# Weight units a step ahead in four slots, channel-first x and context by DMA, routing of two pairs at a time

### Which function is being tuned?

```
gate = sigmoid(x @ gate_w.T + gate_b)                 # 1: gated exclusive scan with a fixed decay per channel
h[t] = sum_{i<t} decay^(t-1-i) * (x[i] @ B_w.T @ C_w.T)
x = ln(x + gate * h)
A = softmax(Sim(x, ctx));  hq = A @ ctx               # 2: attention on the context, both ways
hc = softmax(max_j Sim) @ x
x = ln(x + concat(x, hq, x*hq, x*hc) @ W_qv + b_qv)
top2 of (x @ router_w.T + bias), softmax weights      # 3: 8 experts, 2 a row, and a shared expert
x = ln(x + sum_k w_k * expert_k(x) + shared(x)),  expert(x) = (silu(x@w1) * (x@w3)) @ w2
```

### What does the change do?

- Four weight slots in place of two. Units 0 and 1 are requested ahead of the steps, and step i requests units 2i+4 and 2i+5 after the GpSimd work that frees their slots.
- The host hands over channel-first copies of x and of the context (`xT`, `cT`). Two DMAs a step load them; eight transposes and two copies from PSUM a step are gone, and 512 KB of loads a step are new.
- The biases of the gate and of the closing product are each one matmul of 512 columns a pair, not two of 256.
- The router's logits stay per pair; what follows them is done in odd steps for two pairs. The scatter of a pair moves one step back, and a row buffer is one of four, not three.
- The softmax's scaling on VectorE is two products with a per-partition scalar, not one with a broadcast operand.

```diff
-        stage = a.ring(2, H)
+        stage = a.ring(4, H)
 # SyncE
+            for u in range(2):
+                sp.dma_start(stage[u], wunits[u]).then_inc(w_in[u], 16)
             for i in STEPS:
-                    for u in range(2 * i, min(2 * i + 2, UNITS)):
-                        wait(sp, wlo_s, u - 1)
-                        sp.dma_start(stage[u % 2], wunits[u]).then_inc(w_in[u % 2], 16)
+                if real(i) and real(i + 2):
+                    sp.wait_ge(gate_mm, i + 1)
+                    load_xT(i + 2)
+                if real(i + 1) and i + 1 >= 2:
+                    sp.wait_ge(sim_mm, i)
+                    load_cT(i + 1)
...
+                for u in range(2 * i + 4, min(2 * i + 6, UNITS)):
+                    wait(sp, wlo_s, u - 3)
+                    sp.dma_start(stage[u % 4], wunits[u]).then_inc(w_in[u % 4], 16)
 # GpSimd
-            for i in range(-1, NP + 4):
-                a, c, e = i, i - 2, i - 4
+            for i in range(-1, NP + 5):
+                a, c, e = i, i - 2, i - 5
                 if real(e):
-                    pool.wait_ge(posr_s, e + 1)
+                    pool.wait_ge(posr_s, e // 2 + 1)
 # ScalarE
-                    s_.copy(xT_sb, xT_ps).then_inc(xT_s, 1)
...
-                    s_.copy(cT_sb[n % 2], cT_ps).then_inc(cT_s, 1)
 # VectorE
-                    v.tensor_tensor(two(aexp), two(aexp), rinv[:, :].unsqueeze(2).to_broadcast([P, 2, P]), ALU.mult) \
-                        .then_inc(anorm_s, 1)
+                    for s in range(2):
+                        last = v.tensor_scalar(two(aexp)[:, s, :], two(aexp)[:, s, :], rinv[:, s:s + 1], None, ALU.mult)
+                    last.then_inc(anorm_s, 1)
...
+                if real(d) and d % 2:
+                    h = d // 2
 # TensorE
+                def bias(dst, which):
+                    mm(two(dst), ones_b[0:3, :], bias_b[:, which, :].unsqueeze(1).to_broadcast([3, 2, D]), start=True, stop=False)
...
-                    mm(o, ones_b[0:3, :], bias_b[:, 1, :], start=True, stop=False)
...
-                        last = mm(gate_ps[:, s, :], ones_b[0:3, :], bias_b[:, 0, :], start=False, stop=True)
...
-                if real(n):
...
-                    pair_tr(xT_ps, x_sb[n % 3]).then_inc(xT_mm, 1)
...
-                    wait(pe, x2T_s, d + 1)
...
-                    pair_tr(cT_ps, c_sb[n % 4]).then_inc(cT_mm, 1)
...
+                if a >= 0 and real(a + 1):
+                    pe.wait_ge(th_s, a + 1)
+                    bias(bank(2), 0)
```

More of the change, by code:

```diff
@@ L70, in two, with build @@
     return ap.rearrange("p (s n) -> p s n", s=2)
-def build(nc, x, ctxt, Bw, CwT, gwT, gate_b, log_decay, w_sim, b_sim, W_qv, b_qv, rwT, ebias, wunits,
+def build(nc, x, ctxt, xT, cT, Bw, CwT, gwT, gate_b, log_decay, w_sim, b_sim, W_qv, b_qv, rwT, ebias, wunits,
           c_ident, c_tri, c_iota8, c_iotap, c_jrow, c_ereg, c_third, out, xs, ys, x2d, x2Td):
@@ L88, in bank @@
             return ps[:, i * 512:(i + n) * 512]
-        xT_ps, x1T_ps = bank(0), bank(0)
-        cT_ps, x2T_ps = bank(1), bank(1).bitcast(F16)
+        x1T_ps = bank(0)
+        x2T_ps = bank(1).bitcast(F16)
         gate_ps = bank(2).rearrange("p (s n) -> p s n", s=2)
-        pc_ps, hc_ps = bank(2)[:, 0:2], bank(2)[:, 8:12]
         bp_ps = bank(3).rearrange("p (s n) -> p s n", s=2)
         lg_ps = bank(3)[:, 0:2 * E].rearrange("p (s e) -> p s e", s=2)
-        rank_ps = bank(3)[:, 32:32 + 2 * E].rearrange("p (s e) -> p s e", s=2)
-        total_ps = bank(3)[:, 64:64 + E]
+        rank_ps = bank(3)[:, 32:32 + 4 * E].rearrange("p (s e) -> p s e", s=4)
+        total_ps = bank(3)[:, 96:96 + E]
         cum_ps, hqT_ps = bank(4), bank(4)
@@ L101, in build @@
         s_ps = bank(5)[:, 2 * P:2 * P + 2]
+        pc_ps, hc_ps = bank(5)[:, 2 * P + 8:2 * P + 10], bank(5)[:, 2 * P + 16:2 * P + 20]
         aT_ps = bank(6)[:, 0:2 * P]
@@ L132, in build @@
         zero = sb("zero", [P, 2])
-        place0 = sb("place0", [P, 2], U32)
+        place0 = sb("place0", [P, 4], U32)
         decay = sb("decay", [P, 3, DC])
@@ L136, in build @@
         pad_place = padrow[:, :, D].bitcast(U32)
-        top2 = sb("top2", [P, NSEQ, TOPK])
+        top2 = sb("top2", [P, NSEQ, 8])
         count = sb("count", [P, E])
@@ L158, in build @@
         lg = sb("lg", [P, 2, E])
[L159 to L167, removed]
+        i8 = sb("i8", [P, 4, 8], U32)
+        idxf = sb("idxf", [P, 4, TOPK])
+        oh = sb("oh", [P, 4, TOPK, E])
+        ohb = sb("ohb", [P, 4, E], BF16)
+        place = sb("place", [P, 4, E])
+        pm = sb("pm", [P, 4, TOPK, E])
+        posf = sb("posf", [P, 4 * TOPK])
+        posr = sb("posr", [P, 2, 4 * TOPK], U32)
         cnt_i = sb("cnt_i", [1, E], I32)
@@ L181, in build @@
         dest = sb("dest", [P, TU, 2], U32)
-        AREA = 23200
+        AREA = 22750
         area = sb("area", [P, AREA])
@@ L188, in build @@
         c_sb = a.ring(4, W2)
-        xT_sb = a.take(W2)
+        xT_sb = a.ring(2, W2)
         cT_sb = a.ring(2, W2)
@@ L205, in build @@
         Wqv_sb = a.take(4 * DC * D).rearrange("p (c n) -> p c n", c=4 * DC)
-        stage = a.ring(2, H)
+        stage = a.ring(4, H)
         x2 = a.ring(2, W2)
-        xrow = [a.take(2 * XW).rearrange("p (s n) -> p s n", s=2) for _ in range(3)]
+        xrow4 = [a.take(4 * XW).rearrange("p (s n) -> p s n", s=4) for _ in range(2)]
+        xrow = [xrow4[k // 2][:, k % 2 * 2:k % 2 * 2 + 2, :] for k in range(4)]
         x2T = [a.take(W2).bitcast(F16) for _ in range(2)]
@@ L243, in build @@
         c_in = [sem(f"c_in{i}") for i in range(4)]
-        w_in = [sem(f"w_in{i}") for i in range(2)]
+        xT_in = [sem(f"xT_in{i}") for i in range(2)]
+        cT_in = [sem(f"cT_in{i}") for i in range(2)]
+        w_in = [sem(f"w_in{i}") for i in range(4)]
         x2_out = [sem(f"x2_out{i}") for i in range(2)]
         x2T_out = [sem(f"x2T_out{i}") for i in range(2)]
-        row_out = [sem(f"row_out{i}") for i in range(3)]
+        row_out = [sem(f"row_out{i}") for i in range(4)]
         spare_out, pad_out = sems("spare_out pad_out")
@@ L259, in build @@
         wsc_s, whi_s, wlo_s = sems("wsc_s whi_s wlo_s")
[L261 to L264, removed]
+        bp_mm, gate_mm, x2T_mm, sim_mm, cum_mm, lg_mm, aT_mm, rank_mm, qv_mm, hq_mm, pc_mm, x1T_mm, hc_mm = sems(
+            "bp_mm gate_mm x2T_mm sim_mm cum_mm lg_mm aT_mm rank_mm qv_mm hq_mm pc_mm x1T_mm hc_mm")
+        th_s, x2T_s, aexp_s, aT_s, verow_s, x1_s, hqT_s, x1T_s, x2_s, xhi_s, qT_s = sems(
+            "th_s x2T_s aexp_s aT_s verow_s x1_s hqT_s x1T_s x2_s xhi_s qT_s")
         bpw_s, nsmax_s, vcol_s, gated_s, rinv_s, anorm_s, bn1_s, mv1_s, lg_s, m8_s, i8_s, idx_s, oh_s, ohb_s, xmeta_s = sems(
@@ L332, in load_c, with load_xT, load_cT @@
                 load(c_sb[p % 4], ctxt, p).then_inc(c_in[p % 4], 16)
+            def load_xT(p):
+                sp.dma_start(xT_sb[p % 2], xT[p]).then_inc(xT_in[p % 2], 16)
+            def load_cT(p):
+                sp.dma_start(cT_sb[p % 2], cT[p]).then_inc(cT_in[p % 2], 16)
             sp.dma_start(ident[:, :], c_ident).then_inc(k1_in, 16)
-            load_x(0)
-            load_c(0)
+            load_xT(0)
             for dst, src in [(Bw_sb, Bw), (CwT_sb, CwT), (gm[:, :, 0:D], gwT.rearrange("(c p) n -> p c n", p=P)),
@@ L347, in _ @@
                 sp.dma_start(dst, src).then_inc(k2_in, 16)
+            load_x(0)
+            load_cT(0)
+            load_c(0)
+            load_xT(1)
             load_x(1)
+            load_cT(1)
             load_c(1)
@@ L368, in _ @@
                     load_x(i + 3)
+                for u in range(2 * i + 4, min(2 * i + 6, UNITS)):
+                    wait(sp, wlo_s, u - 3)
+                    sp.dma_start(stage[u % 4], wunits[u]).then_inc(w_in[u % 4], 16)
+                if i >= 0 and real(i + 3):
                     wait(sp, hq_mm, i)
@@ L399, in _ @@
             sp.wait_ge(cnti_s, 1)
-            for i in range(3):
-                sp.wait_ge(row_out[i], 64 * len(range(i, NP, 3)))
+            for i in range(4):
+                sp.wait_ge(row_out[i], 64 * (NP // 4))
             for e in range(E):
@@ L476, in _ @@
                             pool.indirect_dma_start(
-                                out=xs[:, :], out_offset=bass.IndirectOffsetOnAxis(ap=posr[:, e % 2, n:n + 1], axis=0),
-                                in_=xrow[e % 3][:, s, :], in_offset=None).then_inc(row_out[e % 3], 16)
+                                out=xs[:, :], out_offset=bass.IndirectOffsetOnAxis(ap=posr[:, e // 2 % 2, e % 2 * 4 + n:e % 2 * 4 + n + 1], axis=0),
+                                in_=xrow[e % 4][:, s, :], in_offset=None).then_inc(row_out[e % 4], 16)
                 if i >= 0 and 2 * i < UNITS:
@@ L482, in _ @@
                     pool.wait_ge(gated_s, a + 1)
+                    pool.wait_ge(x_in[a % 3], 16 * turn(a, 3) + 16)
                     wait(pool, x1_s, a)
@@ L490, in _ @@
                     pool.wait_ge(xhi_s, c + 1)
```

(133 more changed lines are left out.)

5 lines of the change are left out of this document (2 added, 3 removed).

### What did one profiled run look like?

One profiled execution on the slowest core, in us unless ns is written; L12 is line 12 of the kernel. 1 busy time (PEld: TensorE's weight loads), 2 busy tenths in 40 slices (PEclk: granted clock), 3 DMA queues, 4 the chain that ended last, 5 costly groups with the idle time before them and its releaser, 6 DMA issues.

```text
span 1555.6 us, 35564 instructions
## 1 busy us (share of the span) xinstructions
PE 1452.7 (93%) x11942; PEld 1243.8 (80%) x11943; DVE 838.2 (54%) x2128; ACT 719.3 (46%) x1200; POOL 613.7 (39%) x883
## 2 busy tenths in 40 slices
PE   2899999999999999689999999999999997999995
PEld 1677777777777787578888888888888886888885
DVE  3355655555555656254544544444445444777777
ACT  1455555566655545224444444444444442444443
POOL 0346656666666545411222222222222222444444
PEclk9799999999999999799999999999999999999998
DMA  5223333333333321131122221221221213555553
GB/s 151 62 96 110 116 110 116 122 113 113 115 117 110 103 76 59 66 122 53 59 68 60 62 68 54 68 65 56 68 64 58 68 57 133 171 170 170 170 170 116
DMA packets 110164, 151.65 MB, mean 97 GB/s; under 512 B 12908, under 2 KB 78066, under 8 KB 110066
## 3 DMA queue, kind: packets, MB, share of 16 engines
q1 hardware_dynamic: 88306, 106.19, 23.0%
q0 software_dynamic: 13056, 35.80, 6.3%
q10 hardware_dynamic: 8704, 8.39, 1.5%
HBM read 85.15 MB, written 65.18 MB: 97 GB/s over the span
## 4 chain that ended last, share of the span: by engine, by line
PE 57%; POOL 22%; issue 16%; DVE 2%; DMA 1%; ACT 1%; SPq 1%; POOLq 0%; DVEq 0%
PE ps L1104 35%; PE ps L1168 12%; POOL expert_rows L476 7%; PE ps L1122 5%; POOL wall L466 3%; POOL nrm L448 3%; POOL area L484 2%; POOL area L492 2%; PE ps L1155 2%; POOL nrm L452 1%; POOL nrm L450 1%; POOL nrm L445 1%; PE ps L997 1%; PE ps L1002 0%; DMA area<-in_wunits 0%
## 5 line engine op out<-in xcount | busy, mean ns | idle before, releaser
L1104 PE MATMUL ps<-area,wall 128*128 128x256 f16 x4992 | 579.5, 274 | 10.5 <-DVE area L869 6.9
L1104 PEld LDWEIGHTS ps<-area,wall 128*128 (+1 forms) x4992 | 486.7, 98 | 70.3 <-issue 11.2
L1168 PE MATMUL ps<-wall,area 128*128 x1728 | 200.5, 273 | 4.0 <-issue 2.8
L914 DVE SCALAR_TENSOR_TENSOR area<-area,ps 128x1024 f32<-128x1024 f32 x72 | 87.9, 1221 | 202.5 <-ACT area L644 202.4
L1168 PEld LDWEIGHTS ps<-wall,area 128*128 128x128 f16 x1728 | 167.6, 98 | 28.0 <-issue 8.9
L502 POOL TENSOR_TENSOR dest<-second,area 128x2 uint32<-128x2 uint32 x72 | 13.9, 194 | 407.1 <-ACT area L640 366.2
L507 POOL DMA_INDIRECT expert_out<-area,dest x144 | 140.0, 972 | 82.9 <-POOL dest L502 52.2
L636 ACT CAST area<-area 128x1024 f16<-128x1024 f32 x72 | 75.3, 1046 | 174.4 <-DVE area L908 174.4
L476 POOL DMA_INDIRECT expert_rows<-area,posr x128 | 126.3, 986 | 36.4 <-issue 35.6
L644 ACT ACTIVATE area<-ps 128x1024 f32<-128x1024 f32 x72 | 73.7, 1024 | 143.6 <-PE ps L1104 143.6
L911 DVE TENSOR_TENSOR area<-area 128x1024 f16<-128x1024 f32 x72 | 88.2, 1226 | 81.3 <-ACT area L636 81.3
(11 more groups left out here) (170 smaller groups left out, 2497.0 us busy)
## 6 DMA issues: line engine op xcount, KB each, us to landing
area<-expert_rows SPq DMA_DIRECT2D x72, 258.0 KB, 2.7
area<-expert_out SPq DMA_DIRECT2D x64, 256.0 KB, 4.0
area<-in_wunits SPq DMA_DIRECT2D x54, 256.0 KB, 2.8
area<-in_x SPq DMA_DIRECT2D x32, 256.0 KB, 2.8
area<-in_ctxt SPq DMA_DIRECT2D x32, 256.0 KB, 2.7
x_rows<-area SPq DMA_DIRECT2D x32, 256.0 KB, 2.1
x_cols<-area SPq DMA_DIRECT2D x32, 256.0 KB
area<-x_cols SPq DMA_DIRECT2D x32, 256.0 KB, 2.7
```

The lines of the kernel that those rows point to most:

```text
L914: v.scalar_tensor_tensor(out=tthg, in0=tthg, scalar=1.0, in1=g_ps, op0=ALU.add, op1=ALU.mult).then_inc(thg_s, 1)
L1104: last = mm(acc_ps[:, hch * TR:(hch + 1) * TR], wunit(e, w * DC + ch, pw, hch * P, (hch + 1) * P), xT[:, at:at + TR], start=ch == 0 and k ...
L1168: last = mm(ty_ps[:, h, :], thT[c.slot(2)][:, pa, at:at + P], wdown(ec, hch, pw), start=hch == 0 and k == 0, stop=hch == HC - 1 and k == 2)
```

### How long did it take before?

| | |
|---|---|
| median of three runs | 1558.47 us (1556.93 to 1558.97) |
| the profiled execution: time, span | 1557.44 us, 1555.6 us |
| busy, share of the span: TensorE, VectorE, ScalarE, GpSimd | 93%, 54%, 46%, 39% |
| chain that ended last: TensorE, GpSimd, issue | 57%, 22%, 16% |
| mean DMA traffic | 97 GB/s |

### Did it help?

Faster: a run takes 2.7% less time than it did.

The changed kernel takes 1516.98 us (median of four runs, 1512.1 to 1518.59) against 1558.51 us, a ratio of 0.973 with a 95% interval of 0.9707 to 0.9754: 41.5 us faster. The profiled execution took 1512.1 us, its span is 1510.3 us, 45.3 us less than before.

What follows compares the result with a forecast made beforehand. TensorE was taken to set the front part's pace, with GpSimd's loop close behind at 16.1 us a step. Weight steps 61 us, steps without weights 3 us and the start 4 us gave 68 us: 1490 us, range 1474 to 1514 us.

Steps and rivals of the forecast that it cites:

- That the kernel gets faster, and where: Front part, where TensorE sets the pace: 1490 us predicted, chance of faster 0.94; tile loop and closing part stay.
- the wait for the context's PSUM bank: Front-part weight steps: context's transposes stand 0.99 us for the bank ScalarE's late copy frees; should go with units a step ahead.
- the weights' cost: Front part: weights cost 1.5 us a step, 18.35 against 16.86 us, through ScalarE's 1.97 us wait for a unit.
- GpSimd's loop: Four scatters of 0.97 us, through both stages' norms back to TensorE: about 15.8 us, so a step was taken as 16.1 us.
- The floor of a step without weights: Front part before the change: a step after the last unit takes 16.86 us, from 585.66 to 602.52.
- TensorE's floor after the change: Front-part step bounded by TensorE alone: about 15.8 us, with 0.9 us from eight transposes and perhaps 0.2 us from bias and ranking products.
- The start, put at 4 us: Start of the kernel: two units come early and eight transposes fall away, perhaps 4 us gained.
- The last scatters, 5 us later: End of the front part: last scatters end some 5 us later, behind the first shared-expert products, and should cost nothing.

Runs made afterwards that it cites:

- the weight part: Kernel before with only four weight slots and units 2i+4 and 2i+5 requested in step i behind the load of x: 1534.13 us, ratio 0.9852.

### Why was the prediction wrong?

The change makes the kernel faster by 41.5 us because a step of the front part lost 1.4 us of matmuls: 17.81 us fell to 16.40 us in steps without weights, where TensorE waited for nothing before or after. It is not faster by more because the cost of the weights, 0.94 us a step before and 0.84 us after, went from one wait into another. The forecast was 68 us, nearly all of it from a step with weights that was to fall by 2.25 us to 16.1 us; it fell by 1.51 us to 17.24 us.

- **That the kernel gets faster, and where:** right. In the trace TensorE ends the front part and begins the shared expert 45.5 us sooner, and the profile's whole gain is 45.3 us.
- **That the wait for the context's PSUM bank goes once units come a step ahead:** right. Applied by itself to the kernel before, the weight part brought weight steps from 18.75 to 17.81 us and the kernel from 1557.76 to 1534.13 us.
- **That with this wait the weights' cost goes, but for 0.3 us of GpSimd's loop:** this is the step that failed. With the eight transposes gone TensorE reaches the softmax sooner, and VectorE's scaling of it isn't done: it ends 0.29 us after two GpSimd operations in a row, the weight operation and the addition of x, 3.11 us after it began, and TensorE stands 0.6 us. The prediction priced GpSimd as a loop with a pace of its own; it never asked what VectorE can do while GpSimd runs. The rows to ask it from were there: before, the same scaling of 256 columns took 0.42 us at its shortest and 1.53 us in the median, a spread that its size does not explain. With the weight operation moved behind the first norm, and nothing else changed, weight steps took 16.4 us and the kernel 1494.11 us, 22.9 us less: most of the 26.5 us that were missing. By the rows it is 0.84 us in each of the 22 weight steps that had the cost, 18.5 us; the rest lies within the spread of the runs.
- **That the form of the scaling could matter** was not in the prediction, but it was the first suspect after it. With one broadcast product put back in place of the two the kernel took 1513.43 us and the same steps: the form has no part in it.
- **The floor of a step without weights:** misread. The row at 585.66 us taken for the start of a step shows four matmuls where the row at 602.52 us belongs to a group of eight: the rows that were read began inside the group. The step began at 584.71 us and took 17.81 us, not 16.86 us. A step with weights, counted from matmul records, was put at 18.35 us and took 18.75 us, so the weights' cost before was put at 1.5 us and is 0.94 us. TensorE's floor after the change was put at 15.8 us and is 16.40 us, although the matmuls that went are worth 1.41 us and not the 1.1 us forecast. That the errors nearly cancelled is luck: with the measured steps, 27 x (18.75 - 16.40) gives 63 us, where the prediction had 61 us.
- **The pace of 15.8 us put on GpSimd's loop:** not shown. With the weight operation moved, steps took 16.22 and 16.59 us and TensorE waited for nothing, so the loop bounded no step there; what its own pace is, no run tells.
- **The start, put at 4 us:** not there. Step 3 begins 0.7 us sooner than before. ScalarE's first work on a unit stands in program order ahead of the first gate and waits for the unit's DMA until 36.63 us, against 35.09 us before. The early request gains nothing there: it still stands behind the loads and stores that open the kernel, and goes out at 28.72 us against 29.07 us.
- **The last scatters, 5 us later, cost nothing:** off by about 2 us. SyncE waits for them before it requests the shared expert's fourth load, and TensorE now stands 1.77 us for that load where it did not before. So the first expert tile starts 43.4 us sooner and not 45.5 us; the tiles and the closing part make up 1.9 us.

The parts do not add up singly. The weight part alone is worth 23.6 us. Everything else without it costs 6 us, since with the units requested in their own step the logits then wait 1.4 to 2.5 us for ScalarE, and in twelve of 17 steps the granted clock falls to 0.91 or 0.92. Together they give 41.5 us.

The Trainium skill, page "SBUF — State Buffer", section "Who interferes with whom", states that VectorE and GpSimd share one pair of SBUF ports, that VectorE needs it for products of two SBUF operands and for scalar products in a two-port mode, and that one of the two then blocks for the other's whole instruction. The trace agrees in what it can show: both forms of the scaling, 0.28 us for 128 columns and 0.43 us for 256 when left alone, end 0.28 to 0.30 us after GpSimd's; that ports are the reason, and that the scalar product ran in a two-port mode, no row shows. That page of the Trainium skill also states that whoever issues first gets the pair. The trace doesn't bear that out: by the records the single product began 0.43 us ahead of the GpSimd operation that held it, although GpSimd's recorded spans are rough.

### What carries over to other kernels?

When a wait on one engine is taken away, look at what the engine will reach sooner, and at whether that is ready: here the transposes of the softmax were reached sooner and their input, the scaling, was not. Where a VectorE operation on SBUF lies on the critical path, look at what GpSimd runs at that moment: in the changed kernel the scaling ended 0.28 to 0.30 us behind GpSimd's addition in every one of steps 3 to 31, and before the change its median of 1.53 us against 0.42 us at the shortest was the sign. The order of work on an engine that was only 41% busy was worth 22.9 us here, with not one instruction removed.

### What was not expected of the hardware?

- VectorE did not get in between two GpSimd operations that follow each other directly: it was held by both, 3.1 us in all, in two different forms of the instruction.
- With the weight part alone undone TensorE waited 1.40 to 2.49 us once a step, and the granted clock was 0.93 to 0.95 over the weight steps; in one of them the slow matmuls behind a wait of 1.53 us added 1.76 us, more than the wait itself. Five of 17 such steps kept 1.00 with waits of 1.41 to 1.73 us; why those did stays open. In the kernel before, with waits of up to 1.1 us a step, and in the changed kernel, with up to 0.8 us, the clock was 1.00 in the same stretch.
